# Rows placed by expert with a scatter, instead of a table of row numbers and gathers

**Trace summary.** The page is one execution under the profiler, slowest core; times in us unless marked ns, Lnnn a source line. Parts: engine busy times, 40 slices in busy tenths (PEclk is TensorE's granted clock), DMA queues, the critical chain, the costliest instruction groups (busy, mean ns, idle before and its releaser), DMA issues.

```text
span 762.7 us, 14999 instructions
## 1 busy us (share of the span) xinstructions
PE 628.5 (82%) x3898; PEld 549.3 (72%) x3899; DVE 499.1 (65%) x1669; ACT 337.7 (44%) x738; POOL 259.9 (34%) x236
## 2 busy tenths in 40 slices
PE   6651688988988985338999998979999999899992
PEld 3641577867776874227988897869889889789882
DVE  1788699899999997744564564635555555555551
ACT  1644677776664532003444343434444334344340
POOL 6220122123544554611442342323343333333321
PEclk9886799999998997559999999989999999999997
DMA  9390898877848241351226555372472643732221
GB/s 279 110 331 0 330 329 290 297 263 262 280 175 292 71 144 55 95 203 22 43 35 203 131 151 173 83 207 62 104 227 35 199 126 51 228 87 42 43 30 14
DMA packets 44137, 116.38 MB, mean 153 GB/s; under 512 B 6268, under 2 KB 32832, under 8 KB 37952
## 3 DMA queue, kind: packets, MB, share of 16 engines
q1 hardware_dynamic: 32800, 100.84, 38.2%
q0 software_dynamic: 10752, 14.92, 11.7%
q10 hardware_dynamic: 544, 0.13, 0.1%
HBM read 68.19 MB, written 47.68 MB: 152 GB/s over the span
## 4 chain that ended last, share of the span: by engine, by line
PE 41%; DMA 5%; issue 4%; DVE 3%; DVEq 2%; POOL 1%; ACT 0%; ACTq 0%; POOLq 0%
PE ps L903 35%; DMA xr<-normalised_rows,ids 5%; PE ps L930 4%; PE ps L896 2%; DVE hTl L1455 1%; DVE yb L1482 1%; DVE ys L1487 1%; DVEq L1468 1%; POOL out L504 1%; DVEq L1464 0%; ACTq L662 0%; DVE wsel L1496 0%; POOL xr L495 0%; DVEq L1482 0%; ACT hTh L686 0%
## 5 line engine op out<-in xcount | busy, mean ns | idle before, releaser
L504 POOL DMA_INDIRECT out<-ys,ids_add x56 | 88.3, 1576 | 250.2 <-DVE meta L1499 139.3
L903 PE MATMUL ps<-wset,hTh 128*128 x896 | 160.0, 280 | 7.1 <-DVE hTl L1455 7.1
L903 PEld LDWEIGHTS ps<-wset,hTh 128*128 128x128 f32 x896 | 139.8, 188 | 15.0 <-issue 11.0
L903 PE MATMUL ps<-wset,xrTh 128*128 x448 | 148.9, 414 | 0.9 <-issue 0.2
L680 ACT ACTIVATE hb<-hb 128x512 f32<-128x512 f32 x112 | 70.5, 632 | 134.8 <-DVE hb L1476 134.5
L903 PE MATMUL ps<-wset,hTl 128*128 x448 | 124.8, 278 | 0.0
L1482 DVE TENSOR_TENSOR yb<-ps,bset 128x256 f32<-128x256 f32 x56 | 23.8, 425 | 120.7 <-PE ps L903 120.7
L903 PEld LDWEIGHTS ps<-wset,xrTh 128*128 128x128 f32 x448 | 83.3, 195 | 18.8 <-issue 3.2
L1476 DVE TENSOR_TENSOR hb<-ps,bset 128x512 f32<-128x512 f32 x112 | 76.1, 687 | 26.2 <-PE ps L903 25.3
L903 PE MATMUL ps<-wset,xrTl 128*128 x224 | 90.5, 404 | 0.0
L686 ACT CAST hTh<-ps 128x512 fp32r<-128x512 f32 x112 | 60.3, 589 | 67.4 <-PE ps L930 67.4
(11 more groups left out here) (195 smaller groups left out, 1067.7 us busy)
## 6 DMA issues: line engine op xcount, KB each, us to landing
split_weights<-wset SPq DMA_DIRECT2D x16, 2048.0 KB, 7.4
wset<-split_weights SPq DMA_DIRECT2D x32, 1024.0 KB
wset<-in_ew SPq DMA_DIRECT2D x16, 1024.0 KB, 10.5
bset<-in_eb SPq DMA_DIRECT2D x8, 640.0 KB
normalised_rows<-rows SPq DMA_DIRECT2D x8, 404.2 KB
img<-in_x SPq DMA_DIRECT2D x8, 392.0 KB, 6.5
out<-img SPq DMA_DIRECT2D x16, 196.0 KB
xr<-normalised_rows,ids POOLq DMA_INDIRECT x56, 2.9
```

Of the source, the lines that this page charges most:

```text
L504: pool.indirect_dma_start(out, bass.IndirectOffsetOnAxis(ids_add[:, r % 2, :], 0), ys[:, r % 2, :], None, compute_op=ALU.add).then_inc(s_a ...
L903: last = pe.matmul(dst, rows_k[:, k * 128:(k + 1) * 128], wset[:, bass.ds(column(k) + rest, width)], start=(k == 0 and n == 0), stop=(k == ...
```

**Timings so far.**

| what | before |
|---|---|
| time, median of 3 runs | 758.39 us (757.21 to 767.32) |
| the profiled execution: its time, its span | 764.49 us, 762.7 us |
| busy: PE, DVE, ACT, POOL | 628.5, 499.1, 337.7, 259.9 us |
| DVE hot_row<-iotf,place, 120 to 335 us, 64 instructions | 23.0 us busy |
| DVE table<-ps,table, same stretch, 16 instructions | 5.8 us busy, 5.7 us idle before them |
| PE busy in 280 to 305, 305 to 320, 320 to 340 us | 14.49, 4.61, 5.97 us |
| first chain piece that turns rows of a tile (PE L896) | begins at 340.53 us |
| PE busy and granted clock, 500 to 550 us | 45.11 us, 0.93 |
| PE busy and granted clock, 550 to 600 us | 47.56 us, 1.00 |

**Computes.**

```python
def ffn(x):                                # B, S, D = 16, 196, 256; E = 8; FF = 1024
    flat = x.reshape(-1, D)                # 3136 tokens
    probs = softmax(flat @ gate_w + gate_b)
    top_p, top_i = top_k(probs, 2)
    top_w = top_p / (sum(top_p) + 1e-09)
    comb = zeros((T, E)).at[rows, top_i].add(top_w)
    out = zeros_like(flat)
    for e in range(E):
        h = gelu(flat @ w1[e] + b1[e], approximate=False)
        y = h @ w2[e] + b2[e]
        out = out + comb[:, e:e + 1] * y
    return out

x = conv_block(x)
t = to_tokens(x)
t = t + attention(layernorm(t))
t = t + ffn(layernorm(t))
```

**Change tried.** The normalised rows are written straight to their places: GpSimd issues, for each half image and each of the two choices, an indirect DMA from `rows` to `norm_rows`, now ordered by expert. A row carries its token number as a last element. The one-hot pairs, their products and the table go. The rank products move from `psL` to `psX`, and the counts from `psX` to `psV`. After the counts are known, eight transfers (four each by SP and ScalarE) pad the ends of the experts. A tile's rows are loaded with a plain DMA from ScalarE's queue, three tiles ahead, into eight buffers instead of two; results have four buffers instead of two. An expert's five weight transfers are issued without waiting for each other, and the first two of them already when the hidden layer of the last tile is done.

```diff
-ROW = C + E
+ROW = C + E + 1
-RING = 6
+RING = 8
+XR, YS = 8, 4
...
+        def pad_ends(eng, which):
+
+            eng.wait_ge(s_tab, 1)
+            for e in range(which * E // 2, (which + 1) * E // 2):
+                at = eng.value_load(pad_at[0:1, e:e + 1], min_val=0, max_val=128 * (NONE - 1))
+                eng.dma_start(norm_rows[bass.ds(at, 128), :], padrow[:, :]).then_inc(s_ends[which], 16)
...
# SP
+            def load_expert(e, end=None):
                 p, w = e % 2, WSET // WPARTS
-                if n or e:
-                    sp.wait_ge(s_w, LOAD_E * e + 16 * n)
+                if e:
+                    sp.wait_ge(s_w, LOAD_E * e)
+                for n in range(WPARTS):
+                    if end is not None and n == 0:
+                        sp.wait_ge(s_hb, end * 2)
+                    if end is not None and n == WPARTS // 2:
+                        sp.wait_ge(s_y1, end)
                     sp.dma_start(wset[:, p * WSET + n * w:p * WSET + (n + 1) * w].bitcast(F32),
                                  split_w[e].rearrange("p m n -> p (m n)")[:, n * w:(n + 1) * w]).then_inc(s_w, 16)
...
                 if n == UNITS - EARLY:
                     for a in range(2):
                         sp.wait_ge(s_split[a], 16 * UNITS // 2)
-                if UNITS - EARLY <= n <= UNITS - EARLY + WPARTS:
-                    load_part(0, n - UNITS + EARLY)
-            load_expert(1)
+                    load_expert(0)
+                if n == UNITS - EARLY + 2:
+                    load_expert(1)
+            pad_ends(sp, 0)
...
# POOL
+            def send_rows(g, j):
+
+                at = 2 * g % RING + j
+                if j == 0:
+                    wait_for(pool, "route", "vec", "scale", g)
+                    wait_for(pool, "norm2", "act", "norm1", 2 * g + 1)
+                    pool.tensor_copy(rows[:, at:at + 2, :, C + E:ROW].bitcast(I32).rearrange("p i j r -> p (i j r)"),
+                                     tokid_i[:, 4 * g:4 * g + 4]).then_inc(s_tok, 1)
+                    pool.wait_ge(s_tok, g + 1)
+                    wait_for(pool, "route", "vec", "slots", g)
+                for h in range(2):
+                    for k in range(2):
+                        t = 2 * j + h
+                        pool.indirect_dma_start(norm_rows, bass.IndirectOffsetOnAxis(slot[:, g % 2, k, t:t + 1], 0),
+                                                rows[:, at, h, :], None).then_inc(s_rows[g % (RING // 2)], 16)
...
             for n in range(SLOTS_A):
-                if 0 <= n - HOT_LAG < POOL_HALVES:
-                    hot_cols(pool, n - HOT_LAG)
                 if 0 <= n - LAG["norm"] < B:
                     norm_bias(n - LAG["norm"])
                 if 0 <= n - LAG["soft"] < B:
                     soft_q(n - LAG["soft"])
+                if n >= ROUTE_LAG + 2:
+                    send_rows((n - ROUTE_LAG - 2) // 2, n % 2)
+            send_rows(B // 2 - 1, 1)
...
-                pool.indirect_dma_start(xr[:, r % 2, :], None, norm_rows,
-                                        bass.IndirectOffsetOnAxis(ids[:, r % 4, :], 0)).then_inc(s_xr[r % 2], 16)
...
# ACT, before and within the loop over tiles
+            pad_ends(act, 1)
             act.wait_ge(s_tab, TAB_STEPS)
+            for a in range(RING // 2):
+                act.wait_ge(s_rows[a], 128 * len(range(a, B // 2, RING // 2)))
+            act.wait_ge(s_padw, 32)
+            for a in range(2):
+                act.wait_ge(s_ends[a], 16 * E // 2)
+            def load_rows(i, r):
                 column = act.value_load(tbi[0:1, 1, bass.ds(i, 1)], min_val=0, max_val=NONE)
+                if not isinstance(i, int) or i >= XR:
+                    act.wait_ge(s_go, i - XR + 2 + YS)
+                act.dma_start(xr[:, r % XR, :], blocks[bass.ds(column, 1), :, :].rearrange("c p r -> (c p) r")
+                              ).then_inc(s_xr[r % XR], 16)
...
# PE: rank products, and norm_xT in the same bank
-                wait_for(pe, "norm2", "act", "xT", min(2 * g + 3, B - 1))
-                pe.matmul(psL[0:HALF, CW + 32:CW + 64], upper[:, :], rt[:, 4].rearrange("p t e -> p (t e)"),
+                wait_for(pe, "norm", "act", "xT", min(2 * g + ROUTE_LAG, B - 1))
+                pe.matmul(psX[0:HALF, CW:CW + 32], upper[:, :], rt[:, 4].rearrange("p t e -> p (t e)"),
                           start=True, stop=False)
...
+                if i > ROUTE_LAG and i % 2:
+                    wait_for(pe, "route", "vec", "pos", (i - ROUTE_LAG) // 2)
...
# DVE
-                if n > HOT_LAG:
-                    add_table(n - HOT_LAG - 1)
-                    fill()
...
-                if 0 <= n - HOT_LAG < B:
-                    hot_rows(dve, n - HOT_LAG, fill)
-                    if n - HOT_LAG >= POOL_HALVES:
-                        hot_cols(dve, n - HOT_LAG, fill)
...
+                if g >= 2:
+                    dve.wait_ge(s_rows[(g - 2) % (RING // 2)], 128 * ((g - 2) // (RING // 2) + 1))
                 sig = step("slots", g, "slot2")
+                V.tensor_copy(slot[:, g % 2], v[:, 5:7, :]).then_inc(*sig)
...
# DVE, in finish(), for tiles from the third on
-                    dve.wait_ge(s_add, i * 16 - 16)
+                    dve.wait_ge(s_go, i + 2)
```

More of the change, by code:

```diff
@@ L41 @@
 BN_EPS = LN_EPS = 1e-5
-COLS = -(-TOKENS // 128)
+COLS = -(-TOKENS // 128) + 1
 NONE = E * COLS
-ROW = C + E
+ROW = C + E + 1
 SLOTS = (2 * TOKENS - E) // 128 + E
@@ L74 @@
 SLOTS_A = B + 9
-HOT_LAG = 11
-POOL_HALVES = 14
-RING = 6
+RING = 8
+XR, YS = 8, 4
 def after(stage, engine, name, i):
@@ L134, in moe_block @@
         run = sb("run", [HALF, 2, 5, E])
[L135 to L140, removed]
+        slot = sb("slot", [HALF, 2, 2, 4], U32)
+        padrow = sb("padrow", [128, ROW])
+        pad_at = sb("pad_at", [HALF, E], I32)
         cnti = sb("cnti", [128, E], I32)
         ntl = sb("ntl", [128, 2, E])
-        spare = sb("spare", [128, 1])
         lt = sb("lt", [128, E, E])
         big = sb("big", [128, 2, 64, E])
-        iot = big[:, 0].rearrange("p a e -> p (a e)")[:, 0:NONE].bitcast(I32)
+        iot = big[:, 0].rearrange("p a e -> p (a e)")[:, 0:64].bitcast(I32)
         tb = sb("tb", [128, 5, 64])
@@ L198, in moe_block @@
             xT2 = mem("xT2", [128, 2, 2, HW])
+        xr = sb("xr", [128, XR, ROW])
         xrTh = sb("xrTh", [128, 2, C], FR)
@@ L228, in moe_block @@
         S = {st: {en: sem(f"{st}_steps_of_{en}") for en in STEPS[st]} for st in STEPS}
[L229 to L235, removed]
+        s_rows = [sem(f"rows_sent_to_experts{a}") for a in range(RING // 2)]
+        s_tok = sem("token_numbers_written")
+        s_ends = [sem(f"expert_ends_padded_by_{n}") for n in ("sync", "act")]
         s_res = sem("residual_written")
@@ L245, in moe_block @@
         s_w = sem("expert_weights_loaded")
-        s_xr = [sem(f"rows_loaded{p}") for p in range(2)]
+        s_xr = [sem(f"rows_loaded{b}") for b in range(XR)]
         s_ws = sem("weight_picked")
@@ L340, in _ @@
                 sp.dma_start(gb[:, j, :], gate_b.rearrange("(a n) -> a n", a=1).to_broadcast([HALF, E])).then_inc(s_wa, 16)
-            def load_part(e, n):
+            def load_expert(e, end=None):
                 p, w = e % 2, WSET // WPARTS
-                if n or e:
-                    sp.wait_ge(s_w, LOAD_E * e + 16 * n)
-                if n < WPARTS:
+                if e:
[5 more added lines that the diff above has]
+                        sp.wait_ge(s_y1, end)
                     sp.dma_start(wset[:, p * WSET + n * w:p * WSET + (n + 1) * w].bitcast(F32),
                                  split_w[e].rearrange("p m n -> p (m n)")[:, n * w:(n + 1) * w]).then_inc(s_w, 16)
[L351 to L357, removed]
+                sp.dma_start(bset[:, p * BSET:(p + 1) * BSET],
+                             eb[e:e + 1, :].to_broadcast([128, BSET])).then_inc(s_w, 16)
             sp.wait_ge(s_const, NCONST)
-            sp.dma_start(norm_rows[TOKENS:TOKENS + 128, :], padrow[:, :]).then_inc(s_padw, 16)
+            sp.dma_start(norm_rows[128 * NONE:128 * (NONE + 1), :], padrow[:, :]).then_inc(s_padw, 16)
             sp.dma_start(out[TOKENS:TOKENS + 128, :], padrow[:, 0:C]).then_inc(s_padw, 16)
@@ L378, in _ @@
                                  img[0:HALF, i, 0:2 * C].rearrange("p (j d) -> p j d", j=2)).then_inc(s_res, 16)
[L379 to L387, removed]
                 if n == UNITS - EARLY:
@@ L432, in _ @@
                                      base=0, pattern=[[1, E], [-1, E]], channel_multiplier=0))
-            built(pool.iota(cnti[:, :], pattern=[[0, E]], base=TOKENS + 1, channel_multiplier=1))
-            built(pool.tensor_copy(spare[:, :], cnti[:, 0:1]))
-            built(pool.tensor_copy(tokid[:, :], tokid_i[:, :]))
+            built(pool.iota(padrow[:, C + E:ROW].bitcast(I32), pattern=[[0, 1]], base=TOKENS, channel_multiplier=1))
             built(pool.tensor_copy(iotf[:, :], iot))
-            built(pool.memset(table[:, :], 0.0))
```

(120 more changed lines are left out.)

61 lines of the change are left out of this document (17 added, 44 removed).

**After the run.** Change in run time: -3.7%.

| what | before | after |
|---|---|---|
| median | 759.41 us (757.21 to 767.32, 4 runs) | 730.93 us (729.41 to 731.6, 4 runs) |
| profiled execution: its time, its span | 764.49 us, 762.7 us | 731.6 us, 729.9 us |
| first rows of a tile turned by TensorE | 337.52 us | 318.91 us |
| from there to the end of the span | 425.2 us | 411.0 us |

The ratio is 0.963 (95% interval 0.960 to 0.966): 28.5 us less by the medians. The profiled execution of before was one of its long ones (764.49 us against a median of 759.41), so the two spans differ by more, 32.8 us: 18.6 ahead of the first turning and 14.2 behind it.

A forecast was written before the change was run, and what follows sets the result against it. The prediction took VectorE to bound the image pipeline, nothing to be near full as it drains, and TensorE to limit the tile loop; 758 less 10, 14 and 12 gave 722 us, range 700 to 742.

The forecast's parts named there:

- 12 us lost at changes of expert: Loop over 56 tiles: loading three tiles ahead hides late gathers, about 2 us at each of six changes of expert.
- 10 us for the one-hot rows and table additions: Image pipeline, 200 to 280 us: some 17 us of VectorE work leave, counted as 10 us with other engines close behind.
- 14 us for the draining pipeline: Draining image pipeline: scatters replace the one-hot chain; landing, padding and first load take back some 5 us; 14 us counted.
- as much as the columns: Draining pipeline: an image's scatters, 4 to 6.3 us, cost as much as GpSimd's one-hot columns, 4 of 1.04 us.
- round trips through TensorE: Draining pipeline: one-hot columns alternate with products and additions before the first gather; scatters need no such trip.
- about two steps earlier: End of the image pipeline: the last scatters are issued about two steps earlier, within the 14 us counted there.
- The terms: Gains of 10 us in the image pipeline, 14 us in its draining and 12 us in the tile loop.
- The strongest way to be slower: Image pipeline: scatters of 3 us delay GpSimd's attention step, 3 us more per image, 790 us; chance of slower 0.04.

**Why the prediction was right, and where its sum was too large.**

The main cause of the 28.5 us is two separate things of like size. Rows of a tile are asked for earlier, which is worth 13.0 us: the kernel before with nothing changed but gathers two tiles ahead took 746.1 us against 759.1 us. And the image pipeline and its end are shorter, which makes the other 15 us: from that kernel's 746.1 us to the 730.9 us of after, with the first rows of a tile turned at 334.3 us in the one trace and at 318.9 us in the other.

**The prediction took the loop for bound by TensorE, with 12 us lost at changes of expert because the gather comes late beside the weights. Right.** In the kernel before, TensorE waits 13.0 us for rows in seven places (2.3 us of it at the second tile), and the clock falls with it: around one such change 36 matmuls take 7.62 us in place of 5.48 us, with a mean granted clock of 0.67 from 509 to 517 us. Why the gather is late is seen in the chain of before:

```profile
454.04 0.53 POOL out L504
454.57 1.36 issue
455.93 5.88 DMA xr<-normalised_rows,ids
461.80 0.12 issue
461.92 0.43 PE ps L896 x2
462.43 7.44 PE ps L903 x36
```

GpSimd issues each gather behind an add of 1.58 us. In an undisturbed tile it leaves 3.5 us ahead of the turning (449.19 against 452.65 us) and lands in 2.9 us by the median, so there is half a microsecond to spare. Beside the weights, issued from 450.78 us on, it takes 5.88 us, and there is none. Asked for two tiles ahead, it takes up to 6.7 us to land and nobody waits. That is what the Trainium skill advises in "DMA: Bandwidth & Descriptors", section "Rules for kernel authors": issue the transfer early, compute, and wait late, so that its fixed cost overlaps. The trace agrees, with 13.0 us between the two kernels that differ in this alone. (That the waits too add up to 13.0 us is chance: the slower matmuls come on top, and in the profiled pair the loop is 17.1 us shorter.) The weights, issued at once in after, are no part of it: put back in turn, the kernel takes 730.1 us.

**It took VectorE for the limit of the image pipeline and counted 10 us for the one-hot rows and table additions. Right in kind, about right in size, and the cause shown only in part.** VectorE's load from 200 to 280 us fell from 76.25 to 66.58 us, and image 10 (counted from 0) reached its second norm at 247.07 instead of 257.12 us, 10.1 us earlier. Some 3 us of that lie in the long execution of before: the kernel that differs from it only by earlier gathers has the same image pipeline and was there at 254.26 us. Nor is the rest all load. With 23.7 of 31.8 us of such work put back on VectorE and no waits, image 10 came there at 250.76 us, 3.7 us later than in after, the first turning 8.3 us later, and the kernel took 737.6 us, 6.6 us more. Moving the rank products to another bank, which the prediction gave no price, is worth about another 2.5 us (733.5 us with them put back).

**It counted 14 us for the draining pipeline. This step of the sum is the one that was too large.** The prediction priced the scatters of an image at 4 to 6.3 us, "as much as the columns", took the round trips through TensorE for saved, and had the last issued about two steps earlier. The price was right: 0.96 us and 0.30 between, 1.27 us, 5.1 us for an image. From image 10's second norm to the first turning, before took 80.4 us and after 71.8 us, 8.6 us less and not 14. The lines behind that, first of before, then of after, are the second norm, the step that makes the last places known, and the first turning:

```profile
257.12 1.09 ACT L588 ACTIVATE rows<-img,sm 98x256 f32<-98x256 f32 x2 [0.44 <-DVE sm L1122]
318.75 0.23 DVE L1284 CAST slot<-rv 98x8 int32<-98x8 f32 x1
337.52 0.66 PE L896 MATMUL ps<-ident,xr 128*128 128x128 f32 x2 [6.35 <-DMA xr<-normalised_rows,ids]
```

```profile
247.07 1.09 ACT L540 ACTIVATE rows<-img,sm 98x256 f32<-98x256 f32 x2
299.28 0.22 DVE L1225 CAST slot<-rv 98x8 uint32<-98x8 f32 x1
318.91 0.66 PE L836 MATMUL ps<-ident,xr 128*128 128x128 f32 x2 [20.57 <-DMA xr<-rows_by_expert]
```

The last places are known 19.5 us earlier. From there to the first turning, before needs 18.8 us for its last one-hot pairs, the table and the gathers, and after needs 19.6 us for its scatters and the first load. So the scatters replace the round trips without shortening the path behind the last places; all that the loop starts earlier was gained ahead of it. The reason is a queue. The places of the last three pairs are known at 281.24, 291.98 and 299.28 us, and the eight scatters of a pair take 10.1 us, so GpSimd was behind, and the last scatter left 13.8 us after its place was known. That the queue sets the start of the loop was shown by adding to it: seven more scatters moved the first turning by 9.1 us and the kernel to 736.3 us. The Trainium skill says in "Perfetto Trace Analysis", section "Summary: the profiler window per engine type", that the profile shows only the making of descriptors for a transfer from GpSimd, not its movement of data. This trace agrees: 0.96 us busy, 3.4 us to landing. The first number had to be counted once for each scatter, the second only once, at the end.

The terms add up to 36 us and 28.5 us came. In the profiled pair the three parts are 10.1, 8.6 and 14.2 us, which makes 32.8 us with rounding: the drain gave 5.4 us less than counted and the loop 2.2 us more. By the medians another 4.3 us less came, because the profiled run of before, from whose rows the sum was made, was 5.1 us above its median.

Of the 28.5 us, then, 13.0 are the early rows, 6.6 the part of VectorE's work that was put back, and about 2.5 the bank of the ranks, each by a run that changed it alone (the first in the kernel before, the other two in after). Adding them up supposes that they do not overlap, which no run tested. The remaining 6.4 us are only a remainder that no run took apart; the rest of the one-hot work, its waits and the start of the gathers went with the change, and the queue of scatters came.

The strongest way to be slower, scatters of 3 us that hold up the attention steps of GpSimd, did not come: 64 scatters kept it busy for 68.1 us, 1.07 us each (one took 2.96 us), and from 230 us on GpSimd waited 6.3 us for ScalarE, against 15.3 us before. The 790 us put on it do not follow from its own terms, for 758 us and 16 times 3 us make 806 us.

**What to carry to other kernels.**

A load that just fits in a quiet stretch has no reserve: compare its longest landing beside other traffic, not its median, with the time from issue to use, and ask for it one step earlier before rebuilding what it loads from. Where many small indirect transfers replace a computation, multiply the issue time by their number in the stretch where the last ones are due, for there it is a queue and not a share of an engine. It helps to read in both traces when the last item's input is ready, and how long the path behind it takes: here the one moved by 19.5 us and the other by less than 1. And when a sum is made from one profiled execution, see first where that execution lies among its kernel's runs.

**What the runs showed of the hardware that was not expected.**

Late rows cost more than the wait. With rows loaded one tile ahead TensorE idled some 5 us before many tiles, and the matmuls after it ran slower (1.21 us against 0.73 us for a pair). From 504 to 509 us, behind an idle stretch of 5.05 us, the mean granted clock was 0.51, the lower level of 1.2 GHz; over 500 to 550 us it was 0.93 where the kernel without such waits has 1.00.

Four weight transfers and one of biases in flight at once made GpSimd's adds wait up to 8.2 us for the add before, 59.6 us in all, against 5.1 us with the same transfers in turn. This costs nothing here, but it would where an add is on the chain.
